# Residual sums and pooling sums moved to accumulating DMAs in an eight-core attention kernel over pooled keys

### What does this kernel compute?

```python
g_x = psp(conv1x1(x, g_w, g_b))            # x: (64, 256, 64, 25) f32; C2 = 128
# psp: means over windows of T = 64 for 1, 4, 8 and 16 windows, (n, C2, (1 + 4 + 8 + 16) * 25)
theta = conv1x1(x, theta_w, theta_b)        # (n, C2, 1600), then swapped to (n, 1600, C2)
f = jnp.einsum('bnc,bcs->bns', theta, g_x)  # scores, 1600 positions by pooled keys
f = jax.nn.softmax(f, axis=-2)
y = jnp.einsum('bns,bsc->bnc', f, jnp.swapaxes(g_x, 1, 2))
y = jax.nn.softmax(y, axis=-2)
z = conv1x1(swapped(y), W_w, W_b) + x
return relu(batch_norm(z))                  # inference form, one scale and one shift per channel
```

### Which lines change?

- Each core's x arrives laid out anew by the host: partition first, and for all batches but the first of a core the 1,600 positions of a half in the order (window position, tile, key), so that the four members of each pooled sum lie in four chunks of 400. Batch 0 is laid out by chunks of 400 that hold both halves, and is loaded in four DMAs. The output is laid back by the host.
- The pooling sums of batches 2 to 7 are made by one plain load of chunk 0 from HBM into the sum's buffer and three accumulating DMAs of chunks 1 to 3 from HBM, issued by GpSimd. That of batch 1 stays on GpSimd.
- The low part of theta of batches 1 to 7 is made by VectorE, two operations a batch.
- For batches 0 to 5 ScalarE copies each quarter of the output product from PSUM into one of four buffers, and GpSimd issues a DMA that adds the buffer into x's ring. Then ScalarE applies ReLU to a half (1,600 columns) at a time. Batches 6 and 7 keep VectorE's addition and ReLU by quarters.
- The buffer of the sums of pairs of pairs is single instead of double.
- The orders of all engines and the choice of PSUM banks are new throughout.

```diff
-        pair_sums = sb("pair_sums", [P, CH, N // 2])
-        quad_sums = sb("quad_sums", [P, CH, FINE])
+        quad_sums = sb("quad_sums", [P, 2, CH, FINE])
...
-        quad_probs = sb("quad_probs", [P, 2, N])
+        quad_probs = sb("quad_probs", [P, N])
...
+        out_held = sb("out_held", [P, 4, N // 2])
...
+        HELD = 6
+
+        HELD_AT = ((3, 1, 0, 2), (0, 1, 3, 2), (1, 0, 2, 3), (0, 1, 2, 3), (0, 0, 2, 1), (3, 2, 1, 3))
...
-        pairs_ready = sems("pairs_ready", CH)
-        quads_ready = sem("quads_ready")
+        sums_ready = sem("sums_ready")
+        quad_landed = sems("quad_landed", 2)
+        quad_added = sems("quad_added", 2)
...
-        res_added = sems("res_added", 4)
+        out_taken = sems("out_taken", 4)
+        out_added = sems("out_added", 4)
...
+        x_first = x_ring[:, 0:CH, :].rearrange("p s n -> p (s n)").rearrange("p (c h n) -> p c h n", c=NC, h=CH)
+        x_first_dram = x[0].rearrange("p (c h n) -> p c h n", c=NC, h=CH)
+        out_first_dram = out[0].rearrange("p (c h n) -> p c h n", c=NC, h=CH)
+        x_dram = x.rearrange("b p (h n) -> b p h n", h=CH)
+        out_dram = out.rearrange("b p (h n) -> b p h n", h=CH)
...
+        def x_chunk(b, h, c):
+            return x_first[:, c, h, :] if b == 0 else x_half(b, h)[:, chunk(c)]
+
+        def x_unit(b, k):
+            h, pair = k // 2, k % 2
+            return x_first[:, 2 * pair:2 * pair + 2, h, :] if b == 0 else pairs_of(x_half(b, h)[:, half(pair)])
+
+        def x_rows(b, k):
+            return x_unit(b, k) if b == 0 else x_half(b, k // 2)[:, half(k % 2)]
...
+        def x_all(b, h):
+            return x_first[:, :, h, :] if b == 0 else chunks_of(x_half(b, h))
...
+        SUMMED = 2
+
+        def quad_turn(b):
+
+            return (b - SUMMED) // 2
...
             def load_x(b, h):
-                after(stored[h], LANDED * (b - XBATCHES + 1))
+                for side in range(CH) if b == XBATCHES else (h,):
+                    after(stored[side], LANDED * (b - XBATCHES + 1))
                 for pair in range(2):
                     sp.dma_start(x_half(b, h)[:, half(pair)], x_dram[b, :, h, half(pair)]
                                  ).then_inc(x_landed[b % XBATCHES][h], 16)
 
+            def load_quad(b):
+                after(g_ready, b)
+                sp.dma_start(quad_sums[:, b % 2], x_dram[b, :, :, chunk(0)]).then_inc(quad_landed[b % 2], 16)
+
             def store(b, k):
-                h, pair = k // 2, k % 2
-                sp.wait_ge(relu_done[k], b + 1)
-                sp.dma_start(out_dram[b, h, :, half(pair)], x_half(b, h)[:, half(pair)]).then_inc(stored[h], 16)
-
-            for pair in range(2):
-                for h in range(CH):
-                    sp.dma_start(x_half(0, h)[:, half(pair)], x_dram[0, :, h, half(pair)]
-                                 ).then_inc(first_landed[h][pair], 16)
-            for h in range(CH):
-                sp.wait_ge(first_landed[h][1], 16)
+                if b < HELD:
+                    after(relu_done[k - k % 2], b + 1)
+                else:
+                    after(relu_done[k], b + 1 if k % 2 == 0 else b - HELD + 1)
+                sp.dma_start(out_rows(b, k), x_rows(b, k)).then_inc(stored[k // 2], 16)
+
+            for c in (2, 3, 1, 0):
+                sp.dma_start(x_first[:, c], x_first_dram[:, c]).then_inc(first_landed[c], 16)
+            sp.wait_ge(first_landed[0], 16)
+            load_x(1, 0)
+            load_quad(2)
             load_x(1, 1)
-            load_x(1, 0)
             load_x(2, 0)
+            load_x(3, 0)
+            load_quad(3)
             load_x(2, 1)
+            load_quad(4)
+            load_quad(5)
...
             def pair_half(b, h):
                 after(x_landed[b % XBATCHES][h], LANDED * landings(b))
-                after(quads_ready, b - 1)
-                src = x_half(b, h)
-                nc.gpsimd.tensor_tensor(pair_sums[:, h, :], src[:, 0::2], src[:, 1::2], ALU.add
-                                        ).then_inc(pairs_ready[h], 1)
+                nc.gpsimd.tensor_tensor(out_held[:, h, :], x_half(b, h)[:, half(0)], x_half(b, h)[:, half(1)], ALU.add
+                                        ).then_inc(sums_ready, 1)
 
             def quads(b):
                 after(g_ready, b)
-                for h in range(CH):
-                    after(pairs_ready[h], b)
-                nc.gpsimd.tensor_tensor(quad_sums[:], pair_sums[:, :, 0::2], pair_sums[:, :, 1::2],
-                                        ALU.add).then_inc(quads_ready, 1)
+                after(sums_ready, CH)
+                pair_sums = out_held[:, 0:CH, :]
+                nc.gpsimd.tensor_tensor(quad_sums[:, b % 2], pair_sums[:, :, 0:FINE], pair_sums[:, :, FINE:2 * FINE],
+                                        ALU.add).then_inc(sums_ready, 1)
+
+            def add_quad_part(b, k):
+                if k == 1:
+                    after(quad_landed[b % 2], 16 * (quad_turn(b) + 1))
+                else:
+                    after(quad_added[b % 2], QUAD_PARTS * quad_turn(b) + 16 * (k - 1))
+                nc.gpsimd.dma_start(quad_sums[:, b % 2], x_dram[b, :, :, chunk(k)], accum_op=ALU.add
+                                    ).then_inc(quad_added[b % 2], 16)
+
+            def add_out(b, k):
+                after(out_added[k], 16 * b)
+                after(out_taken[k], b + 1)
+                held = out_held[:, HELD_AT[b][k], :]
+                nc.gpsimd.dma_start(x_rows(b, k), pairs_of(held) if b == 0 else held, accum_op=ALU.add).then_inc(out_added[k], 16)
...
-            def save_theta_lo(b, h):
-                after(theta_hi_ready[h], b + 1)
-                nc.gpsimd.tensor_tensor(theta_lo[:, b % 2, half(h)], theta[:, half(h)],
-                                        theta_hi[:, b % 2, half(h)].bitcast(F32), ALU.subtract
-                                        ).then_inc(theta_lo_ready[h], 1)
...
+            add_quad_part(2, 1)
+            pair_half(1, 0)
             level_1_phi(0)
-            pair_half(1, 0)
+            bn_power()
             pair_half(1, 1)
+            add_quad_part(2, 2)
             quads(1)
...
+            add_out(0, 2)
+            add_out(0, 1)
+            add_out(0, 3)
+            add_out(0, 0)
+            add_quad_part(5, 3)
...
+            add_quad_part(6, 1)
+            add_quad_part(6, 2)
+            save_phi_lo(5)
             save_level_1_lo(4)
+            add_quad_part(7, 1)
+            add_quad_part(6, 3)
             level_1_phi(5)
-            save_theta_lo(5, 1)
-            save_phi_lo(5)
-            save_theta_lo(5, 0)
-            pair_half(6, 0)
+            add_out(2, 1)
+            add_out(2, 0)
+            add_out(2, 2)
+            add_out(2, 3)
...
+            add_quad_part(7, 3)
             save_phi_lo(7)
             level_1_phi(7)
-            save_theta_lo(7, 0)
+            add_out(4, 3)
             save_level_1_lo(7)
+            add_out(4, 0)
+            add_out(4, 2)
+            add_out(5, 3)
+            add_out(4, 1)
+            add_out(5, 2)
+            add_out(5, 1)
+            add_out(5, 0)
...
+            def make_first_theta(c):
+                after(first_landed[c], 16)
+                after(theta_w_landed, 16)
+                for h in range(CH):
+                    mm = nc.tensor.matmul(unit(THETA_AT[0][c // 2])[:, c % 2, :], tw_sb[:, h, :], x_chunk(0, h, c),
+                                          start=(h == 0), stop=(h == CH - 1))
+                if c % 2 == 1:
+                    mm.then_inc(theta_made[c // 2], 1)
...
             def make_g(b):
-                after(quads_ready, b)
+                if b < SUMMED:
+                    after(sums_ready, CH + 1)
+                else:
+                    after(quad_added[b % 2], QUAD_PARTS * (quad_turn(b) + 1))
                 for h in range(CH):
-                    mm = nc.tensor.matmul(banks[:, G_AT[b], 0:FINE], gw_sb[:, h, :], quad_sums[:, h, :],
+                    mm = nc.tensor.matmul(banks[:, G_AT[b], 0:FINE], gw_sb[:, h, :], quad_sums[:, b % 2, h, :],
                                           start=(h == 0), stop=(h == CH - 1))
                 mm.then_inc(g_ready, 1)
...
             keep_clock(24)
-            make_theta(0, 0)
+            make_first_theta(2)
+            make_first_theta(3)
+            make_first_g(1)
+            make_first_theta(0)
             make_first_g(0)
-            make_first_g(1)
-            make_theta(0, 1)
+            make_first_theta(1)
...
             def save_phi_fine(b):
                 after(g_b_landed, 16)
-                after(g_ready, b + 1)
-                after(gT_ready, b)
-                after(phi_fine_lo_ready, b)
-                nc.scalar.activation(phi[:, FINE_COLS].rearrange("p (q k) -> p k q", q=TILES),
-                                     banks[:, G_AT[b], 0:FINE].rearrange("p (k q) -> p k q", q=TILES),
```

(286 more changed lines are left out.)

1302 lines of the change are left out of this document (583 added, 719 removed), and 30 rows, old and new, of tables (SCORE_AT, Y_ORDER).

### What did one profiled run look like?

One profiled execution on the slowest core, in us unless ns is written; L12 is line 12 of the kernel. 1 busy time (PEld: TensorE's weight loads), 2 busy tenths in 40 slices (PEclk: granted clock), 3 DMA queues, 4 the chain that ended last, 5 costly groups with the idle time before them and its releaser, 6 DMA issues. The chain is left out here.

```text
span 298.8 us, 3395 instructions; the slowest of 8 cores (292.6 to 298.8 us)
## 1 busy us (share of the span) xinstructions
PE 276.8 (93%) x1016; PEld 185.2 (62%) x1016; DVE 266.0 (89%) x507; ACT 201.7 (68%) x330; POOL 99.7 (33%) x99
## 2 busy tenths in 40 slices
PE   7979797989989989999899979999999897999993
PEld 7757485747755667567555658666765575555551
DVE  0556859998999999999999998999999999999952
ACT  1338779569659647995498926896589438970674
POOL 1039991605033262332653171364524300000000
PEclk9999979999999999999999997999999999999998
DMA  5599000000005600055002730026300000151255
GB/s 151 163 281 319 18 2 0 2 1 0 0 2 202 234 4 1 0 192 217 32 0 82 251 110 0 1 112 219 111 0 0 2 0 0 55 213 66 110 219 219
DMA packets 10354, 26.83 MB, mean 90 GB/s; under 512 B 1504, under 2 KB 2144, under 8 KB 10336
## 3 DMA queue, kind: packets, MB, share of 16 engines
q1 hardware_dynamic: 9216, 26.22, 25.1%
q10 hardware_dynamic: 1120, 0.40, 0.6%
HBM read 13.51 MB, written 13.11 MB: 89 GB/s over the span
## 5 line engine op out<-in xcount | busy, mean ns | idle before, releaser
L520 PE MATMUL banks<-probs,gT_scaled 100*128 100x400 f32 (+1 forms) x256 | 91.5, 501 | 1.1 <-DVE probs L1387 1.0
L1015 ACT ACTIVATE probs<-banks,neg_max 125x800 f32<-125x800 f32 x64 | 58.8, 922 | 36.1 <-DVE neg_max L1312 34.0
L520 PEld LDWEIGHTS banks<-probs,gT_scaled 100*128 100x128 f32 (+1 forms) x256 | 47.8, 189 | 35.9 <-issue 4.0
L1387 DVE SCALAR_TENSOR_TENSOR probs<-pair_probs,ratio,probs 100x800 f32<-100x800 f32 x64 | 68.0, 1087 | 0.0
L512 PE MATMUL banks<-theta_hi,phi_hi 128*125 128x400 f32 x128 | 54.1, 422 | 8.7 <-DVE y_sb L1396 3.8
L535 PE MATMUL banks<-y_sb,Ww_scaled 128*128 128x400 f32 x128 | 46.3, 503 | 2.0 <-ACT theta L1002 1.0
L475 PE MATMUL banks<-x_ring,tw_sb 128*128 128x400 f32 x128 | 45.8, 502 | 1.6 <-ACT probs L1015 1.0
L513 PE MATMUL banks<-theta_lo,phi_hi 128*125 128x400 f32 x128 | 44.7, 349 | 0.0
L514 PE MATMUL banks<-theta_hi,phi_lo 128*125 128x400 f32 x128 | 44.7, 349 | 0.0
L382 POOL TENSOR_TENSOR theta_lo<-theta,theta_hi 128x800 fp32r<-128x800 f32 x14 | 28.9, 2066 | 47.2 <-ACT theta_hi L1007 47.1
L343 POOL TENSOR_TENSOR pair_sums<-x_ring 128x800 f32<-128x800 f32 x14 | 26.1, 1872 | 38.2 <-DMA x_ring<-in_x 38.2
(11 more groups left out here) (69 smaller groups left out, 301.7 us busy)
## 6 DMA issues: line engine op xcount, KB each, us to landing
x_ring<-in_x SPq DMA_DIRECT2D x32, 400.0 KB, 4.8
out<-x_ring SPq DMA_DIRECT2D x32, 400.0 KB, 2.5
tw_sb<-in_theta_wT ACTq DMA_DIRECT2D x1, 128.0 KB, 6.3
gw_sb<-in_g_wT ACTq DMA_DIRECT2D x1, 128.0 KB, 7.8
Ww_sb<-in_W_wT ACTq DMA_DIRECT2D x1, 128.0 KB, 8.2
tb_sb<-in_theta_b ACTq DMA_DIRECT2D x1, 0.5 KB, 8.8
gb_sb<-in_g_b ACTq DMA_DIRECT2D x1, 0.5 KB, 9.2
bn<-in_bn_params ACTq DMA_DIRECT2D x1, 5.0 KB, 7.8
```

What stands on the lines that cost most here:

```text
L520: nc.tensor.matmul(banks[:, Y_AT[b][c], 0:CW], gT_scaled[0:rows(t), b % 2, t * P:(t + 1) * P], probs[0:rows(t), b % 2, t, chunk(c)], start ...
L1015: nc.scalar.activation(pairs_of(probs[0:WL, b % 2, t, half(h)]), score_ps(b, t, h)[0:WL], ACT.Exp, bias=neg_max[0:WL, b % 2, t:t + 1], acc ...
L1387: nc.vector.scalar_tensor_tensor(out=probs[0:WK, b % 2, t, half(h)], in0=pair_probs[0:WK, b % 2, t // 2, half(h)], scalar=ratio[0:WK, b % ...
```

### How long did it take before?

| | |
|---|---|
| time, median of 3 | 313.91 us (313.11 to 314.91) |
| profiled execution, span of its slowest core | 298.8 us (cores 292.6 to 298.8) |
| TensorE matmuls busy | 276.8 us, 93% of the span |
| VectorE busy | 266.0 us, 89% |
| ScalarE busy | 201.7 us, 68% |
| GpSimd busy | 99.7 us, 33% |
| DMA | 26.83 MB, mean 90 GB/s |
| granted TensorE clock | 0.985 on the slowest core |

### What was expected?

VectorE was taken to bound 80 to 280 us, with TensorE close behind. 6 to 7 us there, plus about 1 us early, less 1 us lost, gave 313.9 - 6.9 = 307.0 us, range 302.0 to 313.5 us.

### Faster or slower?

Slower: a run takes 2.8% more time than it did.

The changed kernel took 321.85 us (median of 5 runs, 321.1 to 343.33), the kernel before in the same job 313.11 us (312.34 to 314.91). The ratio is 1.028, with a 95% interval of 1.0246 to 1.0314: slower. In all five executions of the changed kernel, and by their times in those of the kernel before, two or more cores had a stretch of some 160 us at a granted TensorE clock of 0.81 and set the time, while the profile of before shown above has none, so its span of 298.8 us stands beside times of 313. (The time of an execution is only 1.5 to 2.4 us more than the span of its slowest core.)

What follows compares the result with a forecast made beforehand.

Steps and rivals of the forecast that it cites:

- VectorE bounds the long stretch (80 to 280 us), and loses work: 80 to 280 us: VectorE, busy 198.2 of 200 us, bounds; it loses 9.7 us in all, about 14 us there.
- TensorE is the next limit, 8.7 us away, so 6 to 7 us come out of that stretch: 80 to 280 us: TensorE, same matmuls, busy 191.3 us, leaves 8.7 us, of which 6 to 7 us count as gain.
- Between 30 and 80 us about 1 us gained and 1 us lost: 30 to 80 us: about 1 us gained by chunked start and GpSimd's shorter queue, 1 us lost to VectorE's work.
- Accumulating DMAs land within twice 2.5 us, the time of a plain store: 24 residual and 18 pooling DMAs: at twice a 400 KB store's 2.5 us they still fit beside DMA share 0.22.
- The chunked start: Kernel start: loading in chunks, with GpSimd's shorter queue between 30 and 80 us, gains about 1 us together.
- ScalarE stays off the path: 80 to 280 us: ScalarE's 137.0 us of 200 rise to about 153, off the path if its order fits.
- The way to the other side that was named: GpSimd's accumulating DMAs take 5 us or more, delaying scores about 1 us a batch net; about 318 us. Slower by over 0.5%: 0.16.

### Why was the prediction wrong?

**Main cause.** The pooling sums of batches 1 and 3 came too late. On core 4 of the profiled execution, which had no long stretch at a low clock, TensorE idled 4.4 us for batch 1's sum near 32 us and 5.1 us for batch 3's near 62 us, where before no wait between 28 and 70 us was longer than 1.0 us; and behind each wait it worked at half its clock for 4 to 5 us, so that between 34 and 39 us and between 67 and 70 us it did 14 matmuls instead of 32. Between 30 and 80 us it did 135 matmuls instead of 185. With only the sums of batches 2 and 3 put back on GpSimd the kernel took 291.75 and 293.83 us where the kernel before took 299.07, and 311.57 and 312.08 us where before took 313.4 and the changed kernel 321.85. So pooling batches 2 and 3 by accumulating DMAs cost about 10 us (321.85 - 311.8): the waits and the low clock behind them. The rest of the change gains 5.5 to 6.3 us on cores at full clock and 0.7 to 1.6 us on cores with a long stretch at 0.81. That run took the traffic of those DMAs away as well as the waits. With the traffic kept and one issue moved in GpSimd's list, the waits fell from 9.7 to 7.5 us and the kernel took 298.45 to 300.47 us at full clock, against 303.15 to 305.39 us unaltered on another chip; 19.7 MB of plain loads added to the kernel before cost nothing.

**VectorE bounds the long stretch (80 to 280 us), and loses work: right.** It was forecast to lose 9.7 us in all; on core 4 it went from 267.0 to 253.4 us. That is 3.9 us more than forecast; its merges of coarse probabilities into finer ones, which the forecast did not count, took 68.2 + 32.2 us before and 66.6 + 29.8 us after.

**TensorE is the next limit, 8.7 us away, so 6 to 7 us come out of that stretch: right in size at full clock only.** TensorE's busy time between 80 and 280 us rose by 5.3 us, and the kernel without the waits was 5.5 to 6.3 us faster than before at full clock, against a forecast of 6.9. In the executions with the long stretch at 0.81, from which the forecast's starting point of 313.9 us came, it was 0.7 to 1.6 us.

**Between 30 and 80 us about 1 us gained and 1 us lost: this step failed.** Some 10 us were lost in its place. The forecast counted VectorE's and GpSimd's busy time there and not the order in which GpSimd's list waits. It held that each accumulating DMA has most of a batch's time before its result is needed. From batch 4 on TensorE of core 4 never waited for a pooling sum. For batches 2 and 3 a load and three accumulations, each waiting for the one before, had no such time. The first accumulation of batch 2, issued at 20.0 us while six loads of x were under way, took 11.3 us, the longest of all, and let the second pass at 31.6. Because GpSimd issues in order, its wait for that landing also held up the sum of batch 1, which used no DMA at all. For batch 3 the four DMAs took from 37.8 to 66.7 us, with 5.5 us between the landing of the load and the next issue, and 1.9 us in which the last issue stood behind other work in GpSimd's list.

**Accumulating DMAs land within twice 2.5 us, the time of a plain store: mis-sized.** Medians were 4.6 us from SBUF and 6.5 us from HBM. The nearer row of the kernel before for a transfer from HBM was its load of x:

```profile
x_ring<-in_x SPq DMA_DIRECT2D x32, 400.0 KB, 4.8
```

**The chunked start: its share of the 1 us was not seen.** By 30 us core 4 had done 120 matmuls against 127 before; no run prices the start by itself.

**ScalarE stays off the path: right.** The evictions took 0.82 us each, not 0.93, and ScalarE's total was 215.1 us on the slowest core. Its 164.5 us between 80 and 280 us on core 4 are above the 153 forecast, as work came late.

**The way to the other side that was named is what happened in part.** It had accumulations of 5 us or more hold up the pooled keys by about 1 us a batch, and end at about 318 us. They did hold up the keys, but on core 4 in two waits before 70 us and in none behind it: the two places with the least slack decided, and not the average spacing of the DMAs.

**The clock was not in the sum.** The gain was read from a profile at full clock and taken off a time of 313.9 us, but times of 313 and 322 us are of executions in which some cores run about 160 us at 0.81. On the changed kernel's core 0:

```profile
20.00:50.00 30.00, 23.01 (x86) 16.96 (x85) 17.66 (x37) 14.99 (x28) 15.42 (x20) 0.84 0.66 153
50.00:200.00 150.00, 146.06 (x459) 97.50 (x458) 124.52 (x249) 103.46 (x167) 41.31 (x53) 0.81 0.65 143
200.00:290.00 90.00, 88.36 (x324) 59.52 (x323) 87.38 (x173) 72.51 (x123) 18.25 (x27) 0.99 0.48 108
```

That stretch costs the kernel before 15.9 us (cores of one execution: median 310.4 us with it, 294.5 without), the changed one 19.1 us (318.0 against 298.9), and the one with batches 2 and 3 on GpSimd some 19.5 us (309.7 against 290.2). Why it costs the changed kernel more is argued here and not shown. TensorE had 8.8 us to spare between 80 and 280 us before and 3.6 us after, since VectorE no longer bounds, and a slower TensorE eats the spare time first. By the rows above a matmul took 0.318 us in the stretch and 0.273 us behind it, which for 459 matmuls is 20.9 us; less the spare time of 150 us, an estimate of 18.2 us for the changed kernel and 14.3 us for the kernel before. The loss of 8.7 us would then be 5.0 us at full clock (the ratio of 1.0167 of the unaltered kernel on the other chip) and 3.2 us more in the stretch.

What brings the stretch about stays open. Counted over each core of each execution, 19.7 MB of plain loads added to the kernel before did not make it more frequent (14 of 48, before 16 of 56). An idle stretch of TensorE of 7.1 us, added to the kernel before, went with more (32 of 48). The changed kernel had it on 32 of 40, but on another chip, with both its waits, on none of 32. Whether accumulating traffic of this size brings it was not tried. What part of the gain the residual DMAs bring stays open too: with VectorE's additions back, the kernel took 345.96 us because they came late in its list.

### What carries over to other kernels?

When work moves into DMAs issued by an engine that also computes, read that engine's list in order: each issue that waits for an earlier landing blocks everything behind it, also what needs no DMA. Look for the place where the result is needed soonest, not at the mean spacing; here two waits of some 5 us in the first 70 us outweighed a gain over 200. And a gain can depend on the granted clock, as here 5.5 to 6.3 us at full clock and 0.7 to 1.6 us with a long stretch at 0.81, so compare executions with like clocks before pricing a change.

### What did the runs show of the hardware?

- The granted clock of 0.81 starts behind 40 us and ends near 205 us in the four cores of the changed kernel's profile that have it, though TensorE is as busy behind it (88.4 of 90 us) as in it. The Trainium skill, page "TensorE: Matmul & The Clock Gate", section "Seeing it yourself", tells of a limiter that takes a whole die to 13/16 of the clock while at least three of its cores run dense matmuls, for as long as the load lasts. The level agrees (0.81), and one execution of the changed kernel (343.33 us) had all four cores of a die at a mean of 0.81 over the whole span. In the others it did not hold as long as the load, as it ended under load, nor always for a whole die: with batches 2 and 3 on GpSimd an execution had it on two cores of a die whose other two stayed at 0.99 or more.
- In both waits of core 4 the clock fell to the lower of TensorE's two levels (1.2 GHz, 0.50) while TensorE was idle: idle since 30.3 us, it was at 0.50 by 34 us and back at 1.00 by 40 us, after some 5 us of work; idle since 61.7 us, it was at 0.50 by 64 us and back at 1.00 by 71 us, after some 4 us of work. Between 62 and 68 us the mean is 0.64:

```profile
62.00:68.00 6.00, 1.27 (x2) 0.84 (x3) 6.00 (x8) 2.40 (x5) 2.37 (x3) 0.64 0.96 148
```

- An accumulating DMA of 400 KB from HBM took a median of 6.5 us to land, and up to 11.3 on core 4; plain loads of x of this size had a median of 6.1 us beside them. The Trainium skill, page "DMA: Bandwidth & Descriptors", section "Anatomy of one DMA — SWDGE (gpsimd) path", fits a DMA issued by GpSimd with 2.0 us and bytes over 436 GB/s, an estimate of 2.9 us here. These accumulations, beside other traffic, took over twice that.
- Issuing them took GpSimd's own time: a mean of 1.18 us for each of the 18 from HBM and 0.95 us for each of the 24 from SBUF, 43.1 us in all.
- VectorE's merge of 1,600 columns with two SBUF operands had a median of 1879 ns before and 1877 ns after on core 4, but its longest fell. First before, then after (minimum, median, maximum ns):

```profile
L1379 DVE SCALAR_TENSOR_TENSOR pair_probs<-quad_probs,pair_ratio,pair_probs x16: 1848/1879/3174, 47.7 to 267.8; 100x1600 f32<-100x1600 f32 x16
```
```profile
L1493 DVE SCALAR_TENSOR_TENSOR pair_probs<-quad_probs,pair_ratio,pair_probs x16: 1864/1877/1902, 55.3 to 267.4; 100x1600 f32<-100x1600 f32 x16
```

The Trainium skill, page "SBUF — State Buffer", section "SBUF: two separate sides", says that such an operation and a GpSimd operation that reads SBUF lock each other out for a whole instruction. The trace agrees: the two merges of over 3 us ran beside pooling additions of GpSimd, and with those additions gone the longest is 1.9 us. A smaller merge still took 2.4 us after, against a median of 1.04, beside GpSimd's subtraction for phi's low part.
